# Two-layer graph attention on one core: adjacency cast by DMA, wide per-head additions, high halves before low halves

### Which function is being tuned?

```python
support = (inputs @ weight).reshape(N, H, D).transpose(1, 0, 2)        # N=4096, H=4, D=128
logits = f1 + f2                                                        # f1, f2: one number per node and head
w = where(logits >= 0, logits, 0.2 * logits)
attn = softmax(where(w * adj != 0, w * adj, -1e30), axis=-1) * mask
out = einsum('hij,hjd->hid', attn, support)                             # then bias, + inputs @ proj_w + proj_b
x = layernorm(x + out)                                                  # layer 1 follows: e = (x@ew) @ (x@ew).T, masked softmax, ...
```

### What was edited?

The conversion by ScalarE and its buffers go; GpSimd issues DMAs from the f32 adjacency to the bf16 copy, four to a chunk. ScalarE reads out all eight sums of a head, VectorE adds them in one operation, ScalarE multiplies by the inverse denominator, and VectorE adds to `y` in one operation. TensorE may overwrite a head's sums once ScalarE has read them. The order of the 16 products of a tile changes, and the row spacing of `xs` goes from 130 to 132 elements.

```diff
-XP = DH + 2
+XP = DH + 4
+CAST_STEP = 3
+NK = 4
...
# front stage, SyncE
-                for u in range(2):
-                    sp.wait_ge(bf_stored[u], q * 16 + 16)
+                sp.wait_ge(k.cast[0][q * NK // NQ], 16)
                 sp.dma_start_transpose(k.aT[:, 4 * q:4 * q + 4, :], bf_dram[0:IC, q * IC:(q + 1) * IC]
...
# front stage, GpSimd
+            pool.wait_ge(y_stored[0], (NT - LATE) * 16)
+            for i in range(NK):
+                if i:
+                    pool.wait_ge(mm, NT + CAST_STEP * i)
+                nc.gpsimd.dma_start(bf_dram[0:IC, i * N // NK:(i + 1) * N // NK],
+                                    adj[0:IC, i * N // NK:(i + 1) * N // NK]).then_inc(k.cast[0][i], 16)
...
# attention stage
-    READ_AT = (3, 3, 6, 3)
-
-    ADD_AT = {(0, 5): H - 1, (2, 4): 0, (3, 0): 1, (3, 5): 2}
+    READ_AT = (3, 3, 6, 4)
+
+    SCALE_AT = {(0, 6): H - 1, (1, 6): 0, (3, 1): 1, (3, 7): 2}
+    ADD_AT = {(0, 6): H - 1, (2, 4): 0, (3, 1): 1, (3, 7): 2}
...
# read_out, ScalarE
-        for i in range(IT):
-            last = nc.scalar.activation(part[i], slot(h % 2, i), ACT.Copy,
-                                        scale=k.expo[:, 2, h, bass.ds(c * IT + i, 1)])
-        last.then_inc(s["part_done"], 1)
+        for br in range(2):
+            for i in range(IT):
+                last = nc.scalar.activation(part[:, br, i, :], slot(h % 2, br * IT + i), ACT.Copy,
+                                            scale=k.expo[:, 2 + br, h, bass.ds(c * IT + i, 1)])
+        last.then_inc(s["part_done"], 1)
+
+    def scale_part(act, c, h):
+
+        act.wait_ge(s["den_done"], (c * H + h) * 2 + 2)
         for i in range(IT):
+            last = nc.scalar.activation(part[:, 0, i, 0:DH], part[:, 0, i, 0:DH], ACT.Copy, scale=dinv[:, i:i + 1])
+        last.then_inc(s["part_scaled"], 1)
...
# combine, VectorE
-        for i in range(IT):
-            last = nc.vector.scalar_tensor_tensor(
-                out=part[i], in0=slot(h % 2, IT + i),
-                scalar=k.expo[:, 3, h, bass.ds(c * IT + i, 1)], in1=part[i],
-                op0=ALU.mult, op1=ALU.add)
-        last.then_inc(s["sum_done"], 1)
+        nc.vector.tensor_tensor(out=part[:, 0], in0=part[:, 0], in1=part[:, 1], op=ALU.add
+                                ).then_inc(s["sum_done"], 1)
...
# add_head, VectorE
-        dve.wait_ge(s["den_done"], hh * 2 + 2)
+        dve.wait_ge(s["part_scaled"], hh + 1)
-        for i in range(IT):
-            ys = y[:, i, h * DH:(h + 1) * DH]
-            last = nc.vector.scalar_tensor_tensor(out=ys, in0=part[i][:, 0:DH], scalar=dinv[:, i:i + 1],
-                                                  in1=ys, op0=ALU.mult, op1=ALU.add)
-        last.then_inc(s["y_added"], 1)
+        ys = y[:, :, h * DH:(h + 1) * DH]
+        nc.vector.tensor_tensor(out=ys, in0=part[:, 0, :, 0:DH], in1=ys, op=ALU.add).then_inc(s["y_added"], 1)
...
# attention stage, GpSimd
+            for c in range(1, NIC):
+                for i in range(NK):
+                    n = (c - 1) * NK + i
+                    if n >= 2:
+
+                        pool.wait_ge(s["mask_free"], (n - 1) * NT * H // NK + FREE0)
+                    nc.gpsimd.dma_start(bf_dram[c * IC:(c + 1) * IC, i * N // NK:(i + 1) * N // NK],
+                                        adj[c * IC:(c + 1) * IC, i * N // NK:(i + 1) * N // NK]
+                                        ).then_inc(k.cast[c % 2][i], 16)
...
# products, TensorE
-                    for i in range(2 * IT):
-                        br, it = i // IT, i % IT
-                        for pt in range(2):
+                    for pt in range(2):
+                        for i in range(2 * IT):
+                            br, it = i // IT, i % IT
...
-                    pe.wait_ge(s["sum_done"], c * H + h - 1 + SUM0)
+                    if c * H + h >= 2:
+                        pe.wait_ge(s["part_done"], c * H + h - 1)
...
# ScalarE, after the signs of a group of tiles
-                if c < NIC - 1 and (h, q) in PAIRS:
-                    to_bf(c + 1, PAIRS.index((h, q)))
```

More of the change, by code:

```diff
@@ L60 @@
 OPEN = 2
-PAIR_FROM, PAIR1, STORE1 = 18, (24, 27), (28, 30)
-PAIR2 = (1, 4, 7, 10, 13, 15, 18, 20, 23, 25)
+CAST_STEP = 3
+NK = 4
 KEYS = [[2 * (t - BEHIND), 2 * (t - BEHIND) + 1] if BEHIND <= t < BEHIND + 8 else
@@ L147, in front @@
     m = Map(nc, k.at + (X_BYTES + 31) // 32 * 32)
-    shared_at = m.at
-    k.stage = m("stage", [P, 2, IT, 2 * P], FP32, 4)
-    k.row_bf = m("row_bf", [P, 2, IT, 2 * P], BF16, 2)
     aT_at = m.at
@@ L160, in front @@
     arg = m("arg", [P, 2, H, NT], FP32, 4)
-    den = m("den16", [P, H, NT, 4], F16, 2)
     wuv = m("wuv", [P, KT * 2 * H], FP32, 4)
@@ L175, in front @@
     assert m.at <= nc.sbuf_usable_end, m.at
-    w0T = nc.alloc_sbuf_tensor_at("w0T", [P, H, D], FP32, offset=shared_at)
+    assert m.at <= k.attend_at + 25 * 1024, m.at
+    den = nc.alloc_sbuf_tensor_at("den16", [P, H, NT, 4], F16, offset=k.attend_at + 25 * 1024)
     m = Map(nc, aT_at)
     rows = m("rows", [P, NR, 2, D], F16, 2)
+    w0T = m("w0T", [P, H, D], FP32, 4)
+    assert m.at <= aT_at + NT * IC
     m = Map(nc, aT_at + NT * IC)
@@ L206, in front @@
     y_stored = [sem(f"p0_y_stored{i}") for i in range(2)]
-    bf_stored = [sem(f"p0_bf_stored{i}") for i in range(2)]
-    stage_in = [sem(f"p0_stage_in{i}") for i in range(2)]
+    k.cast = [[sem(f"cast{u}_{i}") for i in range(NK)] for u in range(2)]
     aT_in = sem("p0_aT_in")
-    scaled, x_high, x_low, mm, y_done, s_hi, s_lo, f_ps, f_done, bf_done = (sem("p0_" + n) for n in (
-        "scaled", "x_high", "x_low", "mm", "y_done", "s_hi", "s_lo", "f_ps", "f_done", "bf_done"))
+    scaled, x_high, x_low, mm, y_done, s_hi, s_lo, f_ps, f_done = (sem("p0_" + n) for n in (
+        "scaled", "x_high", "x_low", "mm", "y_done", "s_hi", "s_lo", "f_ps", "f_done"))
     steps, local_done, g_out, arg_done, e_done, fac_done, f2_ps, f2_sb, f2_out, l1_local, l1_out = (
@@ L217, in front @@
     y_t = y0_dram.rearrange("(t p) d -> p t d", p=P)
-    adj_r = adj.rearrange("(c i p) n -> p c i n", i=IT, p=P)
-    bf_r = bf_dram.rearrange("(c i p) n -> p c i n", i=IT, p=P)
     START = [sum(GROUPS[:g]) for g in range(len(GROUPS))]
@@ L318, in _ @@
                     store_y(Y_AT.index(t))
[L319 to L323, removed]
             for y in range(len(Y_AT), NT - LATE):
                 store_y(y)
-                if y in (NT - LATE - 9, NT - LATE - 1):
-                    store_pair(2 if y < NT - LATE - 1 else 3)
             sp.wait_ge(f2_sb, 1)
             sp.dma_start(f2_dram, f2r).then_inc(f2_out, 16)
-            store_pair(4)
             for t in range(NT - LATE, NT):
                 store_y(t)
-            store_pair(5)
             sp.wait_ge(w_low, 8)
@@ L340, in _ @@
                     "i p -> (i p)").partition_broadcast(P)).then_inc(k.f2_in[h], 16)
-            for i in range(len(PAIR2)):
-                store_pair(6 + i)
-                if i == 3:
+            for q in range(NQ):
+                if q == NQ // 2:
                     sp.wait_ge(l1_local, 2)
-                if i >= 3:
-                    turn_quad(i - 3)
-            for q in range(len(PAIR2) - 3, NT // 4):
                 turn_quad(q)
@@ L515, in finish_keys @@
                                      ).then_inc(f_done, 1)
[L517 to L523, removed]
             def copy_turned(t):
@@ L563, in _ @@
                     copy_turned(t - NR + 1)
-                if t in PAIR1:
-                    to_bf(PAIR1.index(t))
             for key in KEYS[NT - LATE]:
@@ L571, in _ @@
             nc.scalar.activation(f2r, f_bank[0][:, 0:P], ACT.Copy).then_inc(f2_sb, 1)
-            to_bf(2)
             act.wait_ge(arg_done, 1)
@@ L575, in _ @@
                                  arg[:].rearrange("p a h t -> p (a h t)"), ACT.Exp).then_inc(e_done, 1)
-            to_bf(3)
             act.wait_ge(arg_done, 2)
@@ L580, in _ @@
                                  arg[:].rearrange("p a h t -> p (a h t)"), ACT.Exp).then_inc(e_done, 1)
-            to_bf(4)
-            to_bf(5)
             act.wait_ge(fac_done, 1)
@@ L588, in _ @@
                 high(act, t)
-                if t in PAIR2:
-                    to_bf(6 + PAIR2.index(t))
         @block.vector
@@ L802, in attend0 @@
     m = Map(nc, k.attend_at)
-    stage, row_bf, aT = k.stage, k.row_bf, k.aT
+    aT = k.aT
     f2b = k.f2b
     m.at += 2 * IC * 4
+    part = m("part", [P, 2, IT, XW], FP32, 4)
     sign = m("sign", [P, 4, 2, IC], BF16, 2)
     mask = m("mask", [P, 4, 2, IC], BF16, 2)
-    k.y_at = m.at
+    assert m.at <= k.attend_at + 25 * 1024, m.at
+    k.y_at = m.at = (nc.sbuf_usable_end - IT * D * 4) // 32 * 32
     y = m("y", [P, IT, D], FP32, 4)
-    part_b = m("part_b", [P, 2, XW], FP32, 4)
     assert m.at <= nc.sbuf_usable_end, m.at
     m = Map(nc, k.spent_at)
-    part_a = m("part_a", [P, 2, XW], FP32, 4)
     den = m("den", [P, IT], FP32, 4)
@@ L819, in attend0 @@
     rstd = m("rstd", [P, IT], FP32, 4)
```

(54 more changed lines are left out.)

### What does the profiler show before the change?

How to read it: one execution, slowest core, us unless ns; L and a number is a source line. 1 busy time by engine, 2 the same in 40 slices (tenths; PEclk the granted TensorE clock), 3 DMA queues, 4 the chain that set the end, 5 groups by cost and what they waited for, 6 DMA issues and landing times. The chain is left out here.

```text
span 2457.6 us, 58353 instructions
## 1 busy us (share of the span) xinstructions
PE 2393.1 (97%) x23701; PEld 1646.8 (67%) x23701; DVE 1666.0 (68%) x4738; ACT 1489.3 (61%) x2392; POOL 242.5 (10%) x305
## 2 busy tenths in 40 slices
PE   6898999999999999999999989999999999999999
PEld 3544999999999999999744445555544444444444
DVE  6678999999999999999965233333433344444553
ACT  3368888888888888877533344443444444444552
POOL 0000000000000000000000011111111211232331
PEclk9999999999999999999999999999999999999999
DMA  8876384848484848453164165555666677889996
GB/s 224 188 227 160 110 197 136 197 135 200 136 196 135 199 135 198 134 130 113 33 145 95 56 142 137 137 146 139 160 153 160 169 180 186 191 202 217 230 236 139
DMA packets 749230, 393.46 MB, mean 160 GB/s; under 512 B 479384, under 2 KB 707488, under 8 KB 746912
## 3 DMA queue, kind: packets, MB, share of 16 engines
q1 hardware_dynamic: 744720, 381.33, 62.8%
q10 hardware_dynamic: 4240, 8.39, 1.1%
HBM read 182.46 MB, written 91.29 MB: 111 GB/s over the span
## 5 line engine op out<-in xcount | busy, mean ns | idle before, releaser
L1058 PE MATMUL bank<-xs,mask 128*128 128x129 f16 x16384 | 969.2, 220 | 21.4 <-DVE mask L1167 18.6
L1058 PEld LDWEIGHTS bank<-xs,mask 128*128 128x128 bf16 x16384 | 950.4, 97 | 40.5 <-DVE mask L1167 32.9
L1096 ACT ACTIVATE sign<-f2b,f 128x512 bf16<-128x512 f32 x1024 | 670.8, 714 | 152.9 <-DVE mask L1167 148.5
L1670 PE MATMUL bank<-v,pT 128*128 128x512 f16 x3072 | 688.4, 379 | 0.3 <-DMA pT<-third_row 0.3
L1167 DVE TENSOR_SCALAR mask<-sign,qm 128x512 bf16<-128x512 bf16 x2048 | 601.4, 349 | 11.1 <-PE bank L1058 0.7
L1670 PEld LDWEIGHTS bank<-v,pT 128*128 128x128 f16 x3072 | 300.2, 98 | 332.8 <-DMA pT<-third_row 0.8
L1643 PE MATMUL bank<-hT 128*128 128x512 f16 (+3 forms) x1728 | 365.4, 361 | 2.3 <-PEq L1267 2.3
L1705 ACT ACTIVATE e_row<-bank 128x512 f32<-128x512 f32 (+2 forms) x136 | 76.1, 559 | 463.0 <-DVE cmax L1773 462.9
L1157 DVE TENSOR_TENSOR sign<-sign,aT 128x1024 bf16<-128x1024 bf16 x512 | 351.1, 686 | 6.2 <-ACT sign L1096 6.2
L1773 DVE CUSTOM_DVE_ANT_0 pr<-bank,neg 128x512 f32<-128x512 f32 (+3 forms) x144 | 93.0, 646 | 374.6 <-PE bank L1643 374.2
L1643 PEld LDWEIGHTS bank<-hT 128*128 128x128 f16 x1728 | 165.7, 98 | 180.4 <-issue 2.8
(11 more groups left out here) (165 smaller groups left out, 1522.5 us busy)
## 6 DMA issues: line engine op xcount, KB each, us to landing
stage<-in_adj_dram SPq DMA_DIRECT2D x128, 512.0 KB, 4.9
adj_scratch<-row_bf SPq DMA_DIRECT2D x128, 256.0 KB, 2.9
neg<-adj_scratch SPq DMA_DIRECT2D x256, 128.0 KB, 2.6
e_scratch<-e_col SPq DMA_DIRECT2D x112, 256.0 KB, 2.4
pr<-e_scratch SPq DMA_DIRECT2D x15, 1024.0 KB, 5.7
y_scratch<-x_in SPq DMA_DIRECT2D x32, 256.0 KB, 4.4
f2b<-f_scratch SPq DMA_DIRECT2D x32, 256.0 KB, 4.3
y<-y_scratch SPq DMA_DIRECT2D x8, 1024.0 KB, 5.8
```

The costliest lines, as they stand in the source:

```text
L1058: op = nc.tensor.matmul(slot(h % 2, i), mask[:, t4, br, it * P:(it + 1) * P], xs[:, h, bass.ds(q * 4 + t4, 1), br, pt, 0:XW].rearrange("p ...
L1096: last = nc.scalar.activation(sign[:, q % 2 * 2 + u, j, :], f2b[:, h % 2, :], ACT.Sign, bias=k.f12[:, h, bass.ds(q * 4 + 2 * u + j, 1)])
L1670: last = nc.tensor.matmul(bank[6 + t % 2][:], pT[:, g // 2, a, g % 2 * 4 + j, :], v[:, b, g * 4 + j, :], start=(g == 0 and j == 0 and a == b),
```

### How fast was the old version?

| | |
|---|---|
| median of 3 | 2462.37 us (2460.13 to 2463.53) |
| the profiled execution: its time / its span | 2459.44 us / 2457.6 us |
| busy: PE, weight loads, DVE, ACT, POOL | 97%, 67%, 68%, 61%, 10% |
| 300 to 1100 us: granted TensorE clock | 1.00 |
| conversions by ScalarE in the attention stage | 112, 1045 ns each |
| HBM read, written | 182.46 MB, 91.29 MB |

### What happened to the run time?

Change in run time: -1.5%.

The changed kernel takes 2,425.51 us (median of 4, 2,421.29 to 2,428.47) where the kernel before takes 2,461.41 us in the same comparison: 35.9 us less, a ratio of 0.9852 with a 95% interval of 0.9835 to 0.9869. The profiled execution took 2,424.76 us, its span 2,423.0 us.

The account below looks back on a forecast made before the run. TensorE was taken to bound the first attention stage, losing 26 us where VectorE's bursts outlast four stored masks; three quarters regained, 19 us, other terms 0: 2,462.4 - 19 = 2,443 us, range 2,418 to 2,460 us.

Parts of the forecast that it names:

- a smaller pitch: First attention stage, TensorE: reverse of the slower end, by product order or wider row spacing, would end below 2,425 us.
- What bounds the stage: First attention stage: TensorE sets the floor, 57.8 ns a product, losing about 26 us where VectorE's bursts outlast four stored masks.
- The bursts: VectorE's work per finished head in the first attention stage: shorter bursts bring back three quarters of 26 us, 19 us.
- 1.0 us less per head: VectorE per finished head: eight operations of 0.30 us become two of 0.69 us, saving 1.0 us.
- The burst for combining and dividing: VectorE's longest burst for a finished head: falls from about 2 us to about 1.1 us, shorter than the store.
- The order of high and low halves: TensorE's products of a tile: the new order leaves the number of products and weight loads unchanged, 0 us.
- strongest way to a slower end: TensorE: products not sharing weights and output slot begin 2 ns later, 33 us, ending at 2,476 us; slower overall 0.11.
- ScalarE's relief and the casting DMAs: ScalarE waits for VectorE, so its changed work is off the path; casts carry fewer bytes and begin early: 0 us.
- The row spacing: Wider row spacing of xs: named only as a possible source of smaller pitch, which would end below 2,425 us.

### Why was the prediction right in most and wrong in one step?

The changed kernel is 35.9 us faster (2,461.4 to 2,425.5 us, ratio 0.9835 to 0.9869). Two causes carry it. The order of a tile's sixteen products, all high halves first, shortens TensorE's time from one product to the next (the pitch) from 57.8 to 56.7 ns; with the old order put back into the changed kernel it took 2,439.6 us, so the order is worth 14.1 us there. The other 21.8 us (2,461.3 to 2,439.6) come in the main from VectorE's work on a finished head, which is shorter and better placed, so that TensorE runs out of masks less often. The forecast was 19 us in all, from the second cause alone. The measured time still lies within its range of 2,418 to 2,460 us because the range reached down for a smaller pitch; the sum itself gave half of the measured gain.

The stage is the time from the start of the first of its 16,384 products to the start of the last. In the profiled executions it took 987.0 us before, 964.2 us in the changed kernel with the old order, and 953.6 us in the changed kernel. "Missing products" are, between 300 and 1,140 us, what the slices of 20 us hold less than the fullest slice of the same kernel.

**What bounds the stage: right in the main.** The forecast was that TensorE sets the pace between VectorE's bursts, and that time is lost only where a burst for a finished head outlasts the four masks in store. Whatever shortened or parted the bursts lowered the number of missing products, and a faster TensorE alone raised it. But no single burst is as long as four tiles of TensorE (3.7 us). In the kernel before, VectorE combined one head's sums from 707.32 to 709.06 us and added them to `y` from 712.27 us on, and TensorE fell short only at the second of the two (windows of its products: stretch, length, busy time and number of products under way, the same for weight loads, clock, DMA share, GB/s):

```profile
706.00:708.00 2.00, 2.00 (x39) 2.00 (x37) 1.00 1.19 286
708.00:710.00 2.00, 2.00 (x38) 2.00 (x36) 1.00 1.10 214
...
712.00:714.00 2.00, 1.72 (x31) 1.55 (x28) 1.00 1.21 302
714.00:716.00 2.00, 1.98 (x32) 1.80 (x33) 1.00 1.19 282
```

The forecast does not name the layer norm's part. Once a chunk VectorE also takes the moments of a finished chunk, four operations of 0.69 us, one after every fourth tile. In the changed kernel they start 3.9 us apart, while TensorE needs 64 x 56.7 ns = 3.6 us for four tiles:

```profile
615.00 0.69 DVE L885 BATCH_NORM_STATS2 stats<-y 128x6 f32<-128x512 f32 x1
618.98 0.68 DVE L885 BATCH_NORM_STATS2 stats<-y 128x6 f32<-128x512 f32 x1
622.87 0.69 DVE L885 BATCH_NORM_STATS2 stats<-y 128x6 f32<-128x512 f32 x1
```

Of the 207 products missing in the changed kernel, 201 are missing in the 14 slices that hold these operations or come right behind them. Outside such slices 161 were missing before and 6 after.

**The bursts, forecast at 19 us: right in size, too simple in kind.** With the old order in the changed kernel the gain is 21.8 us, 22.8 us in the stage, and the missing products fall from 427 to 133, or 294 x 57.8 ns = 17 us. The forecast gave it all to the length of the burst. Part of it is place: with the combining of one head and the additions to `y` of three moved by one or two groups of four tiles, and nothing else changed, the kernel before took 7.7 us less (5.9 us in the stage, 75 missing products). For one head combining and adding were 5.0 us apart and are then 8.3 us apart, time in which VectorE, at 1.65 us for two tiles against TensorE's 1.85, refills the store.

Of the length, one part is width: the two wide additions split again into four each cost the changed kernel 6.8 us (4.5 us in the stage, 71 missing products). Four narrow operations of the kernel before, a multiply and an add in one, occupied VectorE for 1.13 us (707.32 to 708.45 us in its timeline), four plain narrow additions 0.89 us, and a wide one 0.69 us. The forecast took 1.20 us for the four, so its 1.0 us less per head was 0.9. By these durations the simpler operation saves as much of VectorE as the width does: 2 x (1.13 - 0.89) = 0.5 us a head against 2 x (0.89 - 0.69) = 0.4. The burst for combining and dividing, forecast to fall from about 2 to about 1.1 us, went from 1.74 us (707.32 to 709.06) to 1.17 us (694.90 to 696.07). The last row of it before, and the first and last after:

```profile
708.88 0.18 DVE L918 RECIPROCAL dinv<-dinv 128x4 f32<-128x4 f32 x1
...
694.90 0.69 DVE L857 TENSOR_TENSOR part<-part 128x516 f32<-128x516 f32 x1
...
695.89 0.18 DVE L869 RECIPROCAL dinv<-dinv 128x4 f32<-128x4 f32 x1
```

The remainder was not run by itself. By subtraction it is some 7 us of the times (21.8 - 7.7 - 6.8), 12 us of the stage (22.8 - 5.9 - 4.5) and 148 of the 294 missing products, and the subtraction supposes that parts measured in different kernels add up. It holds what ScalarE took over from VectorE (the scaled read of the second branch and the multiplication by the inverse), a denominator operation less, and the earlier release of the sums. The release is the least likely of these: between 300 and 1,200 us of the kernel before the trace records no wait of TensorE for anything but masks.

The Trainium skill, "VectorE: DVE Perf Modes", section on the TRN2 errata, says that latency to SBUF is paid between instructions, so many small tiles pay it each. The trace agrees in kind: four narrow additions take 0.89 us and one of four times the width 0.69 us. It also states (N + 151) / 0.96 ns for an f32 addition, 691 ns at 512 elements; the rows here have 684 ns.

**The order of high and low halves, forecast at 0 us: this is the step that failed.** It was argued that the numbers of products and weight loads stay the same. They do, 16,384 of each, but the time between two products does not: two tiles pass in 1.85 us with the old order and 1.81 to 1.82 us with the new, in either kernel, a full slice of 20 us counting 349 to 351 or 357 products. (57.8 - 56.7) ns x 16,384 = 18 us. In the kernel before, where VectorE's bursts are long, only 10.3 us of it arrived (2,461.3 to 2,451.1), 8.5 us in the stage, as the missing products rose from 427 to 608: 608 x 56.7 ns - 427 x 57.8 ns = 9.8 us given back. In the changed kernel the old order runs at 57.7 ns, so the order is worth 1.0 ns x 16,384 = 16 us. The missing products rise only from 133 to 207, 207 x 56.7 ns - 133 x 57.7 ns = 4.1 us given back, and 14.1 us arrive, 10.6 us in the stage. Pitch less shortfall gives 8 and 12 us, near what the stage measured. The prediction named the reverse, a smaller pitch, as what would bring the time below 2,425 us. Its strongest way to a slower end was that products no longer sharing weights and output would begin later; the change as a whole went the other way.

The Trainium skill, "TensorE: Matmul & The Clock Gate", section "Wait — 56ns, not 53.3ns?", puts the warm time between the starts of back-to-back products at N / 2.4 GHz plus about 2.5 ns. For 129 columns that is an estimate of 56.3 ns. The new order, at 56.7 ns, comes near it; the old order, at 57.8 ns, is about 1 ns slower than the new.

The start times in the traces show where in the old order the nanosecond lies. A low half, which uses the same mask block and the same output slot in PSUM as the high half before it, starts 55.8 ns after it (in the kernel before one of the eight pairs of a tile takes 59.3 ns instead, in the changed kernel with the old order none). The next high half, with a new mask block and a new slot, starts about 59.4 ns after that. In the new order mask block and slot change at every product, and yet in the changed kernel twelve of the sixteen steps of a tile take about 56.7 ns, three 55.8 ns and one 59.2 ns. So it is not the change by itself that costs. Old and new order also differ in how often the half of `xs` changes, and the three were not taken apart: the cause stays open. The row spacing of `xs` is not it: the new order with 130 elements instead of 132 still took 1.81 us for two tiles.

**ScalarE's relief and the casting DMAs, forecast at 0 us: right.** Alone in the kernel before they gave a ratio of 1.0005 (0.9996 to 1.0015). ScalarE's signs waited for VectorE for some 150 us in the stage, so 112 conversions of 1.04 us only filled that wait. By the diff, the casts free the SBUF of the staging buffers, and the buffer of partial sums has doubled.

**The row spacing, of which only a chance was given: open.** With the old spacing the time was 2,430.2 us, with overlapping intervals and no difference in the stage's length (953.9 against 953.6 us), pitch or missing products.

### What carries over to other kernels?

Where an engine looks 97% busy because its pipelined instructions overlap, count the instructions begun in equal slices (a count that takes in those already under way, as here, is some four too high): a full slice gives the pitch, a slice that falls short gives the waiting, and the two can be priced apart. A reordering that leaves every count the same can still change the pitch; on 16,384 short products one nanosecond each brought 10 to 14 us, and the relief of an engine off the path brought nothing. And with a shallow store between producer and consumer, parting two bursts can bring as much as shortening them: 7.7 us for the places, 6.8 us for the wide additions.

### What did the hardware show that was not expected?

Sixteen products of 128x129, each with its own weight load, run at 57.7 to 57.8 ns each when two in a row use the same weights and add to the same 129 columns of PSUM, and at 56.7 ns when weights and slot change every time and the moving operand stays for four products, at a granted clock of 1.00 (2.4 GHz) in both. In the old order the steps alternate, 55.8 ns to the product that shares weights and slot and 59.4 ns to the next one that does not. Sharing the weights saved no weight load: in both orders the profile holds one of 97 to 98 ns for each product.

Casting DMAs of 1 MB (as counted at their bf16 side) from HBM to HBM took a median of 10.4 us from issue to landing, and the 28 of the attention stage kept GpSimd busy for 17.5 us in all; run alone in the kernel before they left the full slice at 350 products and the stage at 987.4 us against 987.0.
